# Local attention of a feed-forward block: the mask added by VectorE while it takes the row extremes, instead of by a matrix product

## The chip, the cores and the metric

One core of a Trainium2 chip runs the kernel. The metric is the device time of one execution, in microseconds (us); the time of a kernel is the median of its runs. TensorE, VectorE, ScalarE, GpSimd and SyncE each run their own instruction list in order, and wait for one another by semaphores. In the profile they are PE (with PEld for its weight loads), DVE, ACT, POOL and SP. PSUM (`PS`) is the memory that TensorE writes; `arena`, `small`, `w_last` and the like are tiles in SBUF.

## What is computed

The kernel is a whole decoder: four layers, each with a self-attention, a cross-attention and a feed-forward part, a layer norm after each, on 4 x 256 tokens of width 128. The change touches one of these twelve parts, the feed-forward part of layer 0, which is itself two layers of local attention with a gated feed-forward:

```
# DEPTH = 2 layers, HEADS = 8, DIM_HEAD = 64, WINDOW = 64, QK_SCALE = 8
h = shift_token(x)
q, k, v = split(h @ wqkv)                       # 8 heads of 64
q, k = rotary_xpos(l2norm(q) * qs, l2norm(k) * ksc)
# queries in blocks of 64; each block sees its own 64 keys and the 64 before
sim  = einsum('bhwid,bhwjd->bhwij', bq * QK_SCALE, bk)
sim  = where(mask, -max_float, sim)             # i < j, i > j + 64, or no key
attn = softmax(sim, axis=-1)
x = x + einsum('bhwij,bhwjd->bhwid', attn, bv) @ wo
h = layernorm(shift_token(x)); a, g = split(h @ w1 + b1)
x = x + (a * gelu(g)) @ w2 + b2
```

## The kernel before

`LocalLayers` holds this part. Its unit of work is one batch of one layer, 256 tokens: `N` = 8 units, n = 0 to 7. A unit goes through four steps, and the loop runs in turns (`turns()`), each working on four units at once: `p` projects queries, keys and values, rotates and normalizes them; `q` does scores, softmax and the products with the values; `r` does the output projection, the residual and the statistics of the norm; `z` does the gated feed-forward. There are 11 turns, m = 0 to 10; those with a `q` are m = 1 to 8 (called turns 1 to 8 below), and in turns 3 to 7 all four steps are at work.

Nothing schedules this: the order of each engine's list is written out by hand, in the bodies of `tensor`, `scalar`, `vector` and `gpsimd`, with the four steps interleaved. Semaphores carry the rest.

Within `q`, the eight heads go as four pairs k = 0 to 3, with g = 4n + k counting pairs. A pair has 128 partitions (two heads of 64 queries) and 512 columns, that is four query blocks w = 0 to 3 with 128 keys each. The chain of a pair, with the lines of the profile:

- `scores`: TensorE first writes the mask into the PSUM bank `PS[:, k % 2]` as a product of an identity with `MBK`, a bf16 copy of the mask (L2785), then adds eight products of 64 x 64 x 128 (L2792). The bank is free for it when the exponentials of pair g - 2 are done.
- `maxima`: VectorE takes the negated maximum of each of the four blocks in one instruction over 128 x 512 (L3126), into `nm`.
- `exps`: ScalarE computes exp(s + nm) in four instructions, one a block, from PSUM into `Pr`, each with its sum into `ss` (L2979, an ACTIVATE and a read of the accumulator).
- `reciprocals` on VectorE (L3131), `probabilities` on GpSimd (L3278), `transposes` on TensorE (L2803), `spread` on VectorE (L3138, PSUM to SBUF), `values` on TensorE (L2813), `out` on ScalarE (L2985).

The other names of the prediction: `project` (L2753), `project_v` (L2763) and `turn` (L2776, the transposes of queries and keys) of `p` on TensorE; `rotate` (L3096 to L3098), `sums`, `inverses` (to L3116) and `queries` (L3121) of `p` on VectorE; `square` (L2955), `value` (L2959) and `keys` (L2969) of `p` on ScalarE; `gate_up` (L2861, L2862) and `down` (L2871) of `z` on TensorE; `normal` (L3002) and `gelu` (L3008) of `z` on ScalarE, with a table load before and behind the gelus; `hidden` (L3168) of `z` on VectorE.

A form of the attention that is used in another part of the kernel, `Attention` with a mask (layer 3's cross-attention, 1133 to 1257 us), already adds its mask on VectorE with `tensor_tensor_reduce` (L506, blocks of 256 columns) and lets ScalarE read the result from SBUF (L450).

Of the kernel before, what the change touches and what calls it, by code (L numbers as in the profile page):

```python
# [6 lines left out]
BF16 = mybir.dt.bfloat16  # L7
U8 = mybir.dt.uint8
ALU = mybir.AluOpType
ACT = mybir.ActivationFunctionType  # L10
AX = mybir.AxisListType

P = 128
# [7 lines left out]
class Signal:  # L21
# [3 lines left out]
    def __init__(self, sem, before, per, iters):  # L25
        self.sem, self.before, self.per = sem, before, per
        self.last = before + per * iters
# [2614 lines left out]
def rotary_tables():  # L2642


    f = np.float32
    half = np.arange(0, 64, 2, dtype=f)
    inv = (f(1.0) / f(10000.0) ** (half / f(64))).astype(f)
    t = np.arange(S, dtype=f)
    fr = t[:, None] * inv[None, :]
    fr = np.concatenate([fr, fr], -1).astype(f)  # L2650
    base = ((half + f(0.4 * 64)) / f(1.4 * 64)).astype(f)
    power = ((t - S // 2) / f(32.0)).astype(f)
    scale = (base[None, :] ** power[:, None]).astype(f)
    scale = np.concatenate([scale, scale], -1)
    cos, sin = np.cos(fr).astype(f), np.sin(fr).astype(f)
    sin[:, 0:32] *= -1
    return np.stack([cos * scale * 8, sin * scale * 8, cos / scale, sin / scale], 1).astype(f)


def local_masks():  # L2660


    i, j = np.arange(64)[:, None], np.arange(P)[None, :]
    first = np.where(j <= i, 0.0, NEG)
    later = np.where((j <= i + 64) & (j >= i), 0.0, NEG)
    m = np.stack([first, later, later, later], 1)
    return np.concatenate([m, m], 0).astype(np.float32)


class LocalLayers:  # L2670
# [5 lines left out]
    def __init__(self, c, layers, tables, maskb, spare):  # L2676
        self.c, self.layers, self.tables, self.maskb = c, layers, tables, maskb
        self.x_ready = c.x_ready
        s, n = c.sig, self.N
        self.shifted = s("shifted", 4, 1)  # L2680
        self.tab_ready = s("tab_ready", 1, 1)
        self.mask_ready = s("mask_ready", 1, 1)
        self.bx_ready = s("bx_ready", 1, 1)
        self.p_done, self.ab_done = s("p_done", 4 * n, 1), s("ab_done", 4 * n, 1)
        self.sq_done, self.ssq_used = s("sq_done", 4 * n, 1), s("ssq_used", 4 * n, 1)
        self.qk_sum = s("qk_sum", 4 * n, 1)
        self.sum_ready, self.log_ready, self.root_ready = s("sum_ready", n, 1), s("log_ready", n, 1), s("root_ready", n, 1)
        self.inv_ready = s("inv_ready", n, 1)
        self.qk0_ready, self.qk1_ready = s("qk0_ready", 2 * n, 1), s("qk1_ready", 2 * n, 1)
        self.vp_done, self.v_ev = s("vp_done", 3 * n, 1), s("v_ev", 3 * n, 1)  # L2690
        self.tr_done = s("tr_done", 4 * n, 1)
        self.q_ev, self.k_ev = s("q_ev", 2 * n, 1), s("k_ev", 2 * n, 1)
        self.s_done, self.mx_done, self.e_done = s("s_done", 4 * n, 1), s("mx_done", 4 * n, 1), s("e_done", 4 * n, 1)
        self.r_done, self.pn_done = s("r_done", 4 * n, 1), s("pn_done", 4 * n, 1)
        self.t_done, self.pt_ev = s("t_done", 4 * n, 1), s("pt_ev", 4 * n, 1)
        self.o_done, self.o_ev = s("o_done", 4 * n, 1), s("o_ev", 4 * n, 1)
        self.y_done, self.x1_ready, self.xb_ready = s("y_done", n, 1), s("x1_ready", n, 1), s("xb_ready", n, 1)
        self.x1t_done, self.h2_ready, self.h2_done = s("x1t_done", n, 1), s("h2_ready", n, 1), s("h2_done", n, 1)
        self.var_ready, self.ln_ready, self.rs_ready = s("var_ready", n, 1), s("ln_ready", n, 1), s("rs_ready", n, 1)
        self.n_ready, self.n_done, self.n_ev = s("n_ready", n, 1), s("n_done", n, 1), s("n_ev", n, 1)  # L2700
        self.ag_done, self.g_ready, self.hid_ready = s("ag_done", 3 * n, 1), s("g_ready", 3 * n, 1), s("hid_ready", 3 * n, 1)
        self.f_done = s("f_done", n, 1)
        self.x2_ready, self.x2t_done, self.xs_ev = s("x2_ready", B, 1), s("x2t_done", B, 1), s("xs_ev", B, 1)
        self.z_ready = s("z_ready", 1)
        t = c.take
        self.XH = t(0, 1024)
        self.XI = t(1024, T, P)
        self.BX = t(2048, T, P)
        self.tab = t(3072, 4, 256)
        self.SQ = t(4096, 2, 512)  # L2710
        self.QA = t(5120, 4, 512)
        self.QB = t(7168, 2, 512)
        self.QT, self.KT = t(8192, 4, 256), t(9216, 4, 256)
        self.Pr = t(10240, 3, 512)
        self.PT = t(11776, 2, 512)
        self.OT = t(12800, 4, 256)
        self.X1 = t(13824, 2, P)
        self.XB = t(14080, 4, P)
        self.H2 = t(14592, 256)
        self.HN = t(14848, 4, P)  # L2720
        self.HNT = t(15360, 256)
        self.GE = t(15616, 3, 256)
        self.HD = t(16384, 3, 256)
        self.MBK = t(17152, 256).bitcast(BF16)
        self.V = spare[:, 0:3072].rearrange("p (n f) -> p n f", n=6)
        small = c.small
        self.nm, self.ss, self.ri = (small[:, 16 * i:16 * i + 16].rearrange("p (c w) -> p c w", w=4) for i in range(3))
        self.st, self.mv2, self.sd2, self.rs2 = small[:, 64:76], small[:, 80:84], small[:, 84:86], small[:, 86:88]
        self.nrm, self.nrt, self.ssq, self.inv = (small[:, 96 + 32 * i:128 + 32 * i].rearrange("p (i h) -> p i h", h=8)
                                                  for i in range(4))  # L2730
# [5 lines left out]
    def tensor(self, pe):  # L2736
        c, PS = self.c, self.c.PS
# [41 lines left out]
        def scores(n, k):  # L2779
            g = 4 * n + k  # L2780
            if g >= 2:
                pe.wait_ge(self.e_done.sem, self.e_done.at(0, g - 1))
            if g == 0:
                pe.wait_ge(self.mask_ready.sem, self.mask_ready.at(0, 1))
            pe.matmul(PS[:, k % 2, :], c.IDB[:, :], self.MBK, start=True, stop=False, skip_group_check=True)  # L2785
            if k == 0:
                pe.wait_ge(self.q_ev.sem, self.q_ev.at(0, 2 * n + 2))
                pe.wait_ge(self.k_ev.sem, self.k_ev.at(0, 2 * n + 2))
            for w in range(4):
                for r in range(2):  # L2790
                    rows = slice(64 * r, 64 * r + 64)
                    ins = pe.matmul(PS[rows, k % 2, w * P:(w + 1) * P], self.QT[rows, k, w * 64:w * 64 + 64],  # L2792
                                    self.KT[rows, k, self.KEYS[w]:self.KEYS[w] + P], start=False, stop=True,
                                    skip_group_check=True)
            ins.then_inc(self.s_done.sem, 1)

# [85 lines left out]
        for p, q, r, z in self.turns():  # L2882
            if q is not None:
                scores(q, 0)
# [62 lines left out]
    def scalar(self, a):  # L2947
        c, PS = self.c, self.c.PS
# [23 lines left out]
        def exps(n, k):  # L2972
            g = 4 * n + k
            a.wait_ge(self.mx_done.sem, self.mx_done.at(0, g + 1))
            if g >= 3:
                a.wait_ge(self.t_done.sem, self.t_done.at(0, g - 2))
            for w in range(4):
                s = slice(w * P, (w + 1) * P)
                ins = a.activation(self.Pr[:, g % 3, s], PS[:, k % 2, s], ACT.Exp, bias=self.nm[:, k, w:w + 1],  # L2979
                                   scale=1.0, accum_out=self.ss[:, k, w:w + 1])  # L2980
            ins.then_inc(self.e_done.sem, 1)

        def out(n, k):
# [92 lines left out]
    def vector(self, v):  # L3076
        c, PS = self.c, self.c.PS
# [44 lines left out]
                .then_inc(self.q_ev.sem, 1)  # L3122

        def maxima(n, k):
            v.wait_ge(self.s_done.sem, self.s_done.at(0, 4 * n + k + 1))
            v.tensor_reduce(self.nm[:, k, :], PS[:, k % 2, :].rearrange("p (w j) -> p w j", w=4), AX.X, ALU.max,  # L3126
                            negate=True).then_inc(self.mx_done.sem, 1)

        def reciprocals(n, k):
            v.wait_ge(self.e_done.sem, self.e_done.at(0, 4 * n + k + 1))  # L3130
# [52 lines left out]
        for d, layer in enumerate(self.layers):  # L3183
            for t in range(2):
                for i, sc in enumerate((layer["qs"], layer["ks"])):
# [3 lines left out]
                    v.tensor_tensor(o[:, 64:96], sin[:, 0:32], sc[:, 32:64], ALU.mult)  # L3189
                    ins = v.tensor_tensor(o[:, 96:128], sin[:, 32:64], sc[:, 0:32], ALU.mult)  # L3190
        ins.then_inc(self.tab_ready.sem, 1)
        v.tensor_copy(self.MBK, self.maskb).then_inc(self.mask_ready.sem, 1)
        v.wait_ge(self.tab_ready.sem, self.tab_ready.at(0, 1))
        for p, q, r, z in self.turns():
            if z == self.N - 1:
# [167 lines left out]
def weights(w):  # L3363
# [42 lines left out]
    n = up.shape[1] * 4  # L3406
# [7 lines left out]
    for h in range(16):  # L3414
# [11 lines left out]
           ("L1a_wdt", wdt), ("L1a_bdt", chunks(w["L1_attn_dt_bias"][:, None])[:, :, 0]),  # L3426
           ("L1a_alog", chunks(w["L1_attn_A_log"]).reshape(P, 32)), ("L1a_D", np.stack([np.diag(d) for d in w["L1_attn_D"].reshape(2, P)], 1)),
           ("L1a_wout", chunks(w["L1_attn_W_out"].T))]
    l0f = [("rotary", rotary_tables().reshape(2, P, 4, 64).transpose(1, 0, 2, 3)),
           ("local", local_masks().reshape(P, 512))]  # L3430
    for d in range(2):
        b1 = np.zeros((2, 384), np.float32)
        b1[:, 0:341] = w["L0_ffn_b1"][d].reshape(2, 341)
# [267 lines left out]
```

## Time and profile before

| | us |
|---|---|
| median of three runs | 1398.18 |
| the runs | 1399.21, 1398.18, 1394.5 |
| the profiled execution | 1395.01 |
| its span, first to last instruction | 1393.2 |
| its mean granted TensorE clock | 0.946 of full speed |
| the local part, `p` of the first unit to `z` of the last | 228 to 498 of the span |

The profile is one execution. Its times count from the span's start. A row of the timeline gives the start, the length, the engine, the line and the operation, and in brackets how long the engine sat idle before it and what ended that. An instruction on DVE or ACT can start before the one ahead of it has ended: the distance between two starts is what one costs its engine when the next stands ready, and the length is what a waiting engine sees.

### The profile page before, as it was taken

The numbers are of one execution on the slowest core, as the hardware profiler recorded it, in microseconds if no ns is written. First come the engines' busy times: TensorE is split into PE (matmuls) and PEld (weight loads), VectorE is DVE, ScalarE is ACT, GpSimd is POOL, SyncE is SP. The second block draws the span as 40 slices with busy tenths as digits, with TensorE's granted clock in tenths as the row PEclk, the third lists the DMA queues.
The fourth block names the chain that finished last, engine by engine and source line by source line (L and its number), as shares of the span: only waits on it lengthen the run. The fifth ranks groups of instructions, "written<-read, shape, count | busy, mean of one in ns | idle before, by whom it ended". The sixth has DMA issues, their size and how long they took to land.

```text
span 1393.2 us, 24021 instructions
## 1 busy us (share of the span) xinstructions
PE 1176.2 (84%) x8789; PEld 784.9 (56%) x8789; DVE 880.1 (63%) x2278; ACT 662.6 (48%) x1934; POOL 470.4 (34%) x411
## 2 busy tenths in 40 slices
PE   6999996788888788877789957896889989996995
PEld 4666683465555554332355735554656657764794
DVE  2555658676766468999765776765366657675234
ACT  4655462456555447564256311463543456663221
POOL 0333201444433216776530002403730024443431
PEclk9999998899999989897899988998999999998998
DMA  9100000000000004443000020002630000000693
GB/s 394 67 1 1 1 1 0 1 1 1 1 1 1 1 24 128 124 126 109 0 2 1 1 85 1 1 2 72 174 104 2 2 1 1 1 1 23 227 302 98
DMA packets 32244, 72.77 MB, mean 52 GB/s; under 512 B 4135, under 2 KB 16172, under 8 KB 31552
## 3 DMA queue, kind: packets, MB, share of 16 engines
q1 hardware_dynamic: 29664, 66.97, 15.0%
q0 software_dynamic: 2464, 4.27, 0.9%
q8 instruction: 71, 1.16, 0.3%
q14 instruction: 45, 0.37, 0.1%
HBM read 66.31 MB, written 8.81 MB: 54 GB/s over the span
## 4 chain that ended last, share of the span: by engine, by line
PE 61%; DVE 19%; ACT 6%; issue 5%; POOL 5%; DMA 3%; SPq 0%; DVEq 0%; POOLq 0%; ACTq 0%
PE PS L712 6%; PE PS L341 4%; DVE PS L2561 4%; PE PS L374 4%; PE PS L778 3%; PE PS L354 3%; PE PS L1283 3%; PE PS L383 2%; PE PS L315 2%; DVE arena L2568 2%; PE PS L2763 2%; PE PS L1299 2%; PE PS L313 2%; PE PS L1662 2%; PE PS L85 1%
## 5 line engine op out<-in xcount | busy, mean ns | idle before, releaser
L579 POOL TENSOR_TENSOR arena<-arena,small 128x768 f32<-128x768 f32 (+1 forms) x64 | 107.8, 1684 | 187.6 <-DVE small L521 117.4
L936 DVE TENSOR_REDUCE arena<-PS 128x2 f32<-128x512 f32 (+1 forms) x192 | 108.8, 609 | 57.4 <-PE PS L706 56.3
L870 ACT ACTIVATE arena<-PS 128x512 f32<-128x512 f32 (+1 forms) x192 | 92.3, 532 | 109.0 <-PE PS L712 109.0
L2368 PE MATMUL PS<-arena,w_consts 128*128 128x512 f32 x128 | 84.3, 748 | 34.2 <-DVE arena L2568 32.4
L712 PE MATMUL PS<-arena 32*128 32x256 f32 (+1 forms) x768 | 99.3, 375 | 13.5 <-DVE arena L936 9.3
L706 PE MATMUL PS<-arena 32*128 32x256 f32 (+1 forms) x768 | 96.3, 376 | 2.5 <-DVE arena L936 1.6
L2612 POOL TENSOR_TENSOR arena<-arena 128x512 f32<-128x512 f32 x64 | 80.4, 1272 | 36.7 <-DVE PS L2561 28.4
L712 PEld LDWEIGHTS PS<-arena 32*128 32x128 f32 x768 | 64.8, 188 | 43.1 <-ACT arena L870 31.1
L3264 POOL TENSOR_TENSOR arena<-arena 128x512 f32<-128x512 f32 x32 | 40.6, 1271 | 139.3 <-DVE arena L3098 139.3
L529 DVE COPY arena<-PS 128x768 f32<-128x768 f32 (+1 forms) x64 | 69.5, 1085 | 24.7 <-PE PS L354 24.7
L2561 DVE TENSOR_TENSOR_SCAN PS<-PS,arena 128x512 f32<-128x512 f32 x64 | 78.7, 1230 | 9.0 <-POOL arena L2612 1.4
L2475 ACT ACTIVATE PS<-arena,w_rest 128x255 f32<-128x255 f32 x128 | 54.9, 468 | 45.7 <-DVE PS L2561 37.7
L2368 PEld LDWEIGHTS PS<-arena,w_consts 128*128 128x128 f32 x128 | 23.5, 219 | 80.2 <-DVE arena L2568 75.7
L2979 ACT ACTIVATE arena<-PS,small 128x128 f32<-128x128 f32 x128 | 45.3, 366 | 47.4 <-DVE small L3126 47.3
L354 PE MATMUL PS<-w_consts,arena 128*128 128x128 f32 x448 | 60.2, 274 | 7.4 <-POOL arena L579 5.9
L706 PEld LDWEIGHTS PS<-arena 32*128 32x128 f32 x768 | 60.7, 188 | 7.2 <-DVE arena L936 4.5
L450 ACT ACTIVATE arena<-arena,small 128x256 f32<-128x256 f32 x128 | 63.1, 497 | 0.5 <-DVE small L506 0.5
L506 DVE CUSTOM_DVE_ANT_0 arena<-PS,arena 128x256 f32<-128x256 f32 x128 | 46.6, 420 | 26.4 <-PE PS L341 26.4
L354 PEld LDWEIGHTS PS<-w_consts,arena 128*128 128x128 f32 x448 | 51.7, 141 | 17.3 <-POOL arena L579 11.0
L457 ACT ACTIVATE arena<-PS 128x256 f32<-128x256 f32 x64 | 24.6, 384 | 76.7 <-PE PS L374 76.7
L85 PE MATMUL PS<-blank,IDB 128*128 128x512 bf16 x192 | 50.3, 412 | 12.3 <-DVE arena L2233 12.3
L511 DVE TENSOR_REDUCE small<-PS 128x2 f32<-128x256 f32 x64 | 32.7, 552 | 33.5 <-PE PS L341 33.5
(470 smaller groups left out, 3003.0 us busy)
## 6 DMA issues: line engine op xcount, KB each, us to landing
w_last<-in_L3fw SPq DMA_DIRECT2D x22, 768.0 KB, 5.7
arena<-rows SPq DMA_DIRECT2D x32, 512.0 KB, 4.9
w_last<-in_L2fw SPq DMA_DIRECT2D x23, 312.0 KB, 3.4
w_last<-in_first SPq DMA_DIRECT2D x1, 4917.5 KB, 22.1
w_rest<-in_rest SPq DMA_DIRECT2D x1, 3904.0 KB, 31.4
w_last<-in_last SPq DMA_DIRECT2D x1, 2884.0 KB, 9.6
w_last<-in_first SPq DMA_DIRECT2D x1, 2176.0 KB, 10.2
L2f_sorted<-in_empty SPq DMA_DIRECT2D x1, 1518.0 KB, 25.3
```

The lines of the kernel that those rows point to most:

```text
L85: pe.matmul(c.PS[:, bank, :], c.IDB[:, :], c.blank[:, :], start=True, stop=True, skip_group_check=True)
L354: ins = pe.transpose(PS[:, 4 + r, b:b + P], self.Pr[:, i % 3, r, a:a + P], c.ident)
L450: ins = a.activation(p, PS[:, i % 2 * 2 + r, col:col + n] if self.mask is None else p, ACT.Exp, bias=self.nm[:, i % 3, r, t:t + 1], scale= ...
L529: v.tensor_copy(self.PT[:, i % 2, :, 0:w], PS[:, 4:6, 0:w]).then_inc(self.pt_ev.sem, 1)
L579: g.tensor_tensor(p, p, ri, ALU.mult).then_inc(self.pn_done.sem, 1)
L706: return pe.matmul(PS[:, bank, t * n:(t + 1) * n], self.QP[rows, i % 8, t * P:(t + 1) * P], self.KP[rows, i % 8, t * step:t * step + n], s ...
L712: return pe.matmul(PS[:, 3 + q % 3, t * n:(t + 1) * n], self.KP[rows, i % 8, t * P:(t + 1) * P], self.QP[rows, i % 8, t * step:t * step + ...
L870: a.activation(self.PT[:, q % 8, :], PS[:, 3 + q % 3, 0:2 * n], ACT.Exp).then_inc(self.e_done.sem, 1)
L936: v.tensor_reduce(dst, src, AX.X, ALU.max, negate=True).then_inc(self.mx_done.sem, 1)
L2368: pe.matmul(PS[:, 6, :], c.ident, self.hC[:, g % 3, :], start=(n == 0), stop=(n == self.N - 1), skip_group_check=True).then_inc(self.acc_d ...
L2561: v.tensor_tensor_scan(self.state(g), self.decay(g), self.dB[:, g % 4, :], 0.0, ALU.mult, ALU.add).then_inc(self.sc_ready.sem, 1)
L2612: g.tensor_tensor(two(self.dB[:, k % 4, :]), two(self.dtu[:, b % 2, :]), self.spread(k, 0), ALU.mult)\
```

## The change

The mask product leaves `scores`; the score products now write the bank themselves (`start=True`), and the wait ahead of them is for the maxima of pair g - 2. The tables of queries are negated on the host, so PSUM holds negated scores, and the mask is negated too. In `maxima`, four `tensor_tensor_reduce` instructions a pair, one a block, read a block of scores from PSUM and the mask from SBUF, write their sum to `Pr` and the minimum of it to `nm`. `exps` reads `Pr` in SBUF, with scale -1, and writes it in place. The wait for the transposes of pair g - 3, which frees `Pr`, moves from `exps` to `maxima`. The bf16 copy of the mask and its semaphore go.

```diff
         def scores(n, k):
             g = 4 * n + k
             if g >= 2:
-                pe.wait_ge(self.e_done.sem, self.e_done.at(0, g - 1))
-            if g == 0:
-                pe.wait_ge(self.mask_ready.sem, self.mask_ready.at(0, 1))
-            pe.matmul(PS[:, k % 2, :], c.IDB[:, :], self.MBK, start=True, stop=False, skip_group_check=True)
+                pe.wait_ge(self.mx_done.sem, self.mx_done.at(0, g - 1))
...
-                                    self.KT[rows, k, self.KEYS[w]:self.KEYS[w] + P], start=False, stop=True,
+                                    self.KT[rows, k, self.KEYS[w]:self.KEYS[w] + P], start=True, stop=True,
...
         def exps(n, k):
             g = 4 * n + k
             a.wait_ge(self.mx_done.sem, self.mx_done.at(0, g + 1))
-            if g >= 3:
-                a.wait_ge(self.t_done.sem, self.t_done.at(0, g - 2))
             for w in range(4):
                 s = slice(w * P, (w + 1) * P)
-                ins = a.activation(self.Pr[:, g % 3, s], PS[:, k % 2, s], ACT.Exp, bias=self.nm[:, k, w:w + 1],
-                                   scale=1.0, accum_out=self.ss[:, k, w:w + 1])
+                ins = a.activation(self.Pr[:, g % 3, s], self.Pr[:, g % 3, s], ACT.Exp, bias=self.nm[:, k, w:w + 1],
+                                   scale=-1.0, accum_out=self.ss[:, k, w:w + 1])
...
         def maxima(n, k):
-            v.wait_ge(self.s_done.sem, self.s_done.at(0, 4 * n + k + 1))
-            v.tensor_reduce(self.nm[:, k, :], PS[:, k % 2, :].rearrange("p (w j) -> p w j", w=4), AX.X, ALU.max,
-                            negate=True).then_inc(self.mx_done.sem, 1)
+            g = 4 * n + k
+            v.wait_ge(self.s_done.sem, self.s_done.at(0, g + 1))
+            if g >= 3:
+                v.wait_ge(self.t_done.sem, self.t_done.at(0, g - 2))
+            for w in range(4):
+                s = slice(w * P, (w + 1) * P)
+                ins = v.tensor_tensor_reduce(self.Pr[:, g % 3, s], PS[:, k % 2, s], self.maskb[:, s], 1.0, 3.0e38,
+                                             ALU.add, ALU.min, self.nm[:, k, w:w + 1])
+            ins.then_inc(self.mx_done.sem, 1)
...
-        v.tensor_copy(self.MBK, self.maskb).then_inc(self.mask_ready.sem, 1)
```

The list of TensorE at the second pair of a turn with all four steps. Before: the gate and up products of `z`, the mask product, the scores, then the transposes of the pair ahead.

```order
L2861 MATMUL PS<-arena,w_last 128x256
L2862 MATMUL PS<-arena,w_last 128x256
L2785 MATMUL PS<-arena,IDB 128x512 [waits e_done]
L2792 MATMUL PS<-arena 64x128 x8
L2803 MATMUL PS<-w_consts,arena 128x128 [waits o_ev,pn_done]
```

After:

```order
L2856 MATMUL PS<-arena,w_last 128x256
L2857 MATMUL PS<-arena,w_last 128x256
L2787 MATMUL PS<-arena 64x128 [waits mx_done]
L2787 MATMUL PS<-arena 64x128 x7
L2798 MATMUL PS<-w_consts,arena 128x128 [waits o_ev,pn_done]
```

One product of 512 columns has left TensorE, and the wait has moved to the first score product; all else stands in the order of before.

The list of VectorE at the fourth pair, behind the scaling of the queries (`inverses`). Before:

```order
L3116 TENSOR_TENSOR arena<-arena,small 128x512
L3126 TENSOR_REDUCE small<-PS 128x4 [waits s_done]
L3138 COPY arena<-PS 128x512 [waits o_done,t_done]
L3121 COPY arena<-PS 128x4x128 [waits tr_done]
L3131 RECIPROCAL small<-small 128x4 [waits e_done]
```

After:

```order
L3109 TENSOR_TENSOR arena<-arena,small 128x512
L3124 ISA arena,small<-PS,w_last 128x128 [waits t_done,s_done]
L3124 ISA small 128x1
L3124 ISA arena,small<-PS,w_last 128x128
L3124 ISA small 128x1
L3124 ISA arena,small<-PS,w_last 128x128
L3124 ISA small 128x1
L3124 ISA arena,small<-PS,w_last 128x128
L3124 ISA small 128x1
L3137 COPY arena<-PS 128x512 [waits o_done,t_done]
L3114 COPY arena<-PS 128x4x128 [waits tr_done]
```

One instruction has become four, each with a read of its accumulator behind it (`ISA small 128x1`), ahead of the `spread` of the pair before (L3138, now L3137) and of `queries`.

## Rows read from the trace of the kernel before

**Rows 1.** Busy time in two full turns: PE, PEld, DVE, ACT, POOL; then the clock.
```profile
300.00:360.00 60.00, 50.41 (x430) 33.85 (x428) 41.23 (x100) 35.04 (x107) 24.41 (x21) 1.00 0.00 1
```

**Rows 2.** Timeline, front of turn 4: start, length, instruction, [idle before, releaser].
```profile
335.88 0.58 ACT L3002 ACTIVATE arena<-PS,w_last 128x256 f32<-128x256 f32 x1
...
336.51 0.19 PEld L2861 LDWEIGHTS PS<-arena,w_last 128*128 128x128 f32 x1 [0.27 <-ACT arena L3002]
...
336.90 0.59 PE L2861 MATMUL PS<-arena,w_last 128*128 128x256 f32 x2
...
340.42 0.38 PE L2785 MATMUL PS<-arena,IDB 128*128 128x512 bf16 x1
...
340.72 0.85 PEld L2792 LDWEIGHTS PS<-arena 64*64 64x64 f32 x16 [0.42 <-issue]
```

**Rows 3.** Timeline, middle of turn 4.
```profile
347.71 0.18 DVE L3131 RECIPROCAL small<-small 128x4 f32<-128x4 f32 x1 [2.31 <-ACT arena L2979]
...
350.16 1.41 PEld L2871 LDWEIGHTS PS<-w_last,arena 128*128 128x128 f32 x12 [0.46 <-DVE arena L3168]
```

**Rows 4.** Timeline, end of turn 4.
```profile
359.16 0.68 DVE L3126 TENSOR_REDUCE small<-PS 128x4 f32<-128x512 f32 x1
...
359.76 0.68 DVE L3138 COPY arena<-PS 128x512 f32<-128x512 f32 x1
359.87 0.37 ACT L2979 ACTIVATE arena<-PS,small 128x128 f32<-128x128 f32 x1 [3.70 <-DVE small L3126]
...
362.70 0.42 PEld L2776 LDWEIGHTS PS<-w_consts,arena 128*128 128x128 f32 x4 [1.18 <-ACT arena L2969]
```

**Rows 5.** Timeline of VectorE in layer 3's cross-attention: four masked minima, first and last.
```profile
1181.68 0.42 DVE L506 CUSTOM_DVE_ANT_0 arena<-PS,arena 128x256 f32<-128x256 f32 x1 [0.86 <-PE PS L341]
...
1183.07 0.08 DVE L506 DVE_READ_ACCUMULATOR2_ANT small<- 128x1 f32 x1
```

**Rows 6.** Groups by line and shape, VectorE, sums of two tiles: busy us, mean ns.
```profile
L3096 DVE TENSOR_TENSOR arena<-PS,arena 128x512 f32<-128x512 f32 x32 | 21.9, 684 | 3.8 <-PE PS L2753 3.8
...
L948 DVE TENSOR_TENSOR arena<-PS,small 128x128 f32<-128x128 f32 x24 | 7.0, 291 | 0.8
```

**Rows 7.** Timeline of ScalarE: exponential from PSUM, four from SBUF, and what follows each.
```profile
24.78 0.50 ACT L450 ACTIVATE arena<-PS,small 128x256 f32<-128x256 f32 x1
...
25.23 0.42 ACT L438 ACTIVATE arena<-PS 128x256 f32<-128x256 f32 x1
...
1180.90 0.50 ACT L450 ACTIVATE arena<-arena,small 128x256 f32<-128x256 f32 x1
...
1182.87 0.37 ACT L439 ACTIVATE arena<-PS 128x256 f32<-128x256 f32 x1
```

**Rows 8.** Groups by line, 235 to 500 us: busy us, mean ns; idle before.
```profile
L2785 PE MATMUL PS<-arena,IDB 128*128 128x512 bf16 x32 | 12.8, 400 | 0.0
```

**Rows 9.** Timeline of VectorE ahead of the first unit.
```profile
230.93 0.41 DVE L3192 CAST arena<-w_last 128x512 bf16<-128x512 f32 x1
231.27 0.68 DVE L3096 TENSOR_TENSOR arena<-PS,arena 128x512 f32<-128x512 f32 x1
```

**Rows 10.** Timeline, turn 2, the products of the values.
```profile
290.87 0.30 PEld L2763 LDWEIGHTS PS<-w_last,arena 128*128 128x128 f32 x2 [0.82 <-ACT w_last L2959]
```

**Rows 11.** The chain that ended last, turns 5 and 6: start, length, work.
```profile
381.66 2.27 PE PS L2871 x12
383.93 1.71 PE PS L2763 x2
...
414.77 1.60 PE PS L2871 x12
416.38 0.86 PE PS L2763 x2
```

**Rows 12.** Busy time and clock in the same two places, columns as in Rows 1.
```profile
382.00:386.00 4.00, 4.00 (x24) 2.50 (x24) 3.86 (x14) 2.23 (x11) 1.60 (x2) 0.57 0.03 6
...
415.00:419.00 4.00, 4.00 (x33) 2.63 (x33) 3.90 (x13) 2.93 (x13) 1.71 (x2) 1.00 0.00 0
```

More of the change, by code:

```diff
@@ L2681, in __init__ @@
         self.tab_ready = s("tab_ready", 1, 1)
-        self.mask_ready = s("mask_ready", 1, 1)
         self.bx_ready = s("bx_ready", 1, 1)
@@ L2723, in __init__ @@
         self.HD = t(16384, 3, 256)
-        self.MBK = t(17152, 256).bitcast(BF16)
         self.V = spare[:, 0:3072].rearrange("p (n f) -> p n f", n=6)
@@ L3428, in weights @@
            ("L1a_wout", chunks(w["L1_attn_W_out"].T))]
-    l0f = [("rotary", rotary_tables().reshape(2, P, 4, 64).transpose(1, 0, 2, 3)),
-           ("local", local_masks().reshape(P, 512))]
+    l0f = [("rotary", rotary_tables().reshape(2, P, 4, 64).transpose(1, 0, 2, 3)
+            * np.array([-1, -1, 1, 1], np.float32)[None, None, :, None]),
+           ("local", -local_masks().reshape(P, 512))]
     for d in range(2):
```

## The prediction

> **What bounds the kernel now.** I read the busy time by stretches first. In two full turns of the local part TensorE is busy for 50 of 60 us, VectorE for 41, ScalarE for 35 [rows 1], so no engine is full, and a turn is as long as a chain that changes engines. The chain that ended last says where, and the timeline of one full turn, turn 4, says how tight each place is. Three places matter.
>
> Front: TensorE runs through the scores of the first pair, the projections, gate and up, and the scores of the second pair almost without a gap. It depends on ScalarE at one point: the first gate product waits for `normal` (L3002), which stands behind the first pair's exponentials [rows 2].
>
> Middle: VectorE is idle for 2.31 us until the second pair's exponentials end, then does its reciprocal and what stands behind it up to `hidden`, for which TensorE's `down` waits [rows 3].
>
> End: the fourth pair's maxima stand on VectorE behind `inverses`. ScalarE has waited 3.70 us when they end, runs the four exponentials, then `keys`, and TensorE waits 1.18 us for `keys` before the last transposes of the turn; the next turn's scores follow from those [rows 4].
>
> So a pair's maxima and exponentials are not all alike: those of the fourth pair are on the path whole, those of the first in part, of the second only the exponentials, and the third pair's end in waits for `probabilities` and `project_v` that are longer.
>
> **The change part by part.**
>
> Maxima. The nearest thing in the trace is layer 3's masked minimum over 256 columns: four of them, each with its accumulator read, take 1183.07 - 1181.68 = 1.39 us, and the last read ends 0.08 later [rows 5]. Ours have 128 columns. From 512 to 128 columns a sum of two tiles falls from 684 to 291 ns [rows 6], 0.131 us per 128 columns, so four should take 1.39 - 4 x 0.131 = 0.87 us. The reduction of now occupies VectorE for 359.76 - 359.16 = 0.60 us and is seen 0.68 us after its start [rows 4]; the new set occupies 0.87 and is seen after 0.95. That is 0.27 more in both senses, and 32 x 0.27 = 8.6 us of VectorE in all, most of it beside its idle time.
>
> The row shows that the fixed part of these instructions is mostly hidden: each is 0.42 us long, but the next starts 0.35 after it [rows 5]. The Trainium skill, VectorE: DVE Perf Modes, in its section on the TRN2 errata, speaks against a cut like this one: latency is exposed between instructions, a large tile pays it once and many small tiles each, and it advises tiles of 512 elements and more; its formula for such an fp32 sum is (N + 151) / 0.96 ns. By it, an estimate, four instructions of 128 would take 1.16 us where one of 512 takes 0.69. The row on the distance between starts speaks for less, and the sum below goes by the row.
>
> Exponentials. They now read SBUF. Over 256 columns from PSUM the next instruction starts 25.23 - 24.78 = 0.45 us behind; four from SBUF take 1182.87 - 1180.90 = 1.97 us [rows 7]. The difference, 1.97 - 4 x 0.45 = 0.17 us a pair, does not grow with the columns if it is in the access, so I take 0.17 here too. Bounds: nothing, and 0.17.
>
> Mask products. 32 products, 12.8 us busy [rows 8]. At the second pair of a full turn the product starts at 340.42 and the scores' weights load at 340.72 [rows 2], so at most 0.30 us goes. Part of that is a load that will stand there anyway; 512 columns at 2.4 GHz, the level of a granted clock of 1.00, are 0.21, and I take that. At the other three pairs TensorE waits for something later (`keys`, `probabilities`, `value`), and the product lies in that wait: nothing.
>
> Waits moved. The maxima's wait for the transposes of pair g - 3 costs nothing: TensorE does those before the scores that the maxima need anyway. Nor was TensorE waiting for the bank, since the mask product that carried this wait has no idle time before it [rows 8].
>
> The bf16 copy of the mask: VectorE starts it at 230.93 and the first rotation at 231.27, back to back [rows 9], and everything of the first unit hangs on that rotation: -0.34 us, once.
>
> A full turn (3 to 7). Front: the first exponentials end 0.27 + 0.17 = 0.44 later, `normal` ends at 336.90 instead of 336.46, and the gate product, which needed its weights loaded by 336.90, starts between 0.05 and 0.24 later [rows 2]; I take 0.15. Then the mask product, -0.21. Middle: the second exponentials take 0.17 more, and VectorE and `down` with them. End: 0.27 + 0.17. Together 0.15 - 0.21 + 0.17 + 0.44 = 0.55 us, five times 2.75.
>
> The others. Turn 1 has no `r` or `z`, and GpSimd hides all but the last pair, whose `spread` is late by 0.27. In turn 2 the second pair gives -0.12 (the mask product less 0.09 by which the output projection is late) + 0.17; the third pair is bare here, as TensorE waits 0.82 us for `value`, which stands behind its exponentials [rows 10]: + 0.44; the fourth + 0.27: 0.76 in all. Turn 8 has no `p` that fills the wait at the front: 0.44 - 0.21 + 0.17 + 0.44 = 0.84.
>
> Sum: 0.27 + 0.76 + 2.75 + 0.84 - 0.34 = 4.3 us more.
>
> The clock. In turn 5 the `down` products and the first of `project_v` took 2.27 and 1.71 us, in turn 6 1.60 and 0.86 [rows 11], at a granted clock of 0.57 against 1.00 [rows 12]: the clock fell to its lower level once in five full turns, after the waits in the middle, and cost 1.5 us. The change lengthens these waits and takes a product out of them, so I expect one more such fall: + 1.5. That is a choice; none to four are possible.
>
> **Against the times.** The profiled execution took 1395.0 us, 3.2 below the median of the runs; one run lies beside it, two at 1398 to 1399. The sum of 5.8 gives 1400.8 on the profiled execution and 1404.0 on the median. I take the middle, 1402.4.
>
> **The rivals.**
>
> More falls of the clock. If it falls in four more full turns instead of one, 3 x 1.5 = 4.5 us come on top: 1406.9. For it: TensorE's waits grow in each of these turns. Against it: four of the five came through the same waits at a granted clock of 1.00.
>
> Each minimum pays for itself. If an instruction starts only when the one before has ended, at the 291 ns of the 128-column sum [rows 6], a set takes 4 x 0.291 + 0.08 = 1.24 us until it is seen instead of 0.95: 0.29 more, twice in a full turn, in turn 2 and in turn 8, once in turn 1, 15 times in all: 4.4 us, 1406.8. The distances of [rows 5] speak against it. The rule of VectorE: DVE Perf Modes in the Trainium skill is this case.
>
> Not slower. If ScalarE reads SBUF as fast as PSUM for these 128 columns, and the scores follow the product ahead at once (-0.30), the first pair's 0.27 is absorbed before 336.90, the middle costs nothing, and a full turn is 0.27 - 0.30 = -0.03 us. Turns 1, 2 and 8 then give about 0.27 + 0.34 + 0.24, the start -0.34: + 0.4 in all, and below nothing from the point at which one fall of the clock less comes (-1.5): -1.1, or 1395.5 counted from the middle of the two times as above. For it: the price of reading SBUF comes from rows of another size.
>
> **How the numbers follow.** The forecast has 0.52, and the number of falls spreads it from + 3 to + 8; the clock 0.12; each minimum for itself 0.10; not slower 0.26. A measurement of this kernel tells about 0.3%, 4.2 us, from no change. The forecast gives 0.34 slower and 0.18 within, the two that add to it 0.22 slower, the last 0.19 within and 0.07 faster: 0.56, 0.37 and 0.07. The range goes from 1397 (two us above the profiled execution) to 1408, which takes in the two dearer rivals.
>
> **What would show it.** In the profile after: four minima a pair 0.22 us apart and about 0.95 from the first start to the exponentials; exponentials that follow one another 0.04 us later than they did; ScalarE's wait ahead of the fourth pair's exponentials still ended by VectorE; scores that start 0.1 behind the up product; a granted clock below 1 in the middle of two full turns. The prediction is wrong if the distance of the minima is near 0.3, if the exponentials keep their distance, or if TensorE's waits in the middle go with lower clocks throughout.

## The result, and the profile after

| | before | after |
|---|---|---|
| median of the runs, us | 1396.34 (1394.46 to 1399.21) | 1413.83 (1411.51 to 1415.90) |
| ratio, 95% interval | | 1.011 (1.0084 to 1.0135) |
| span of the profiled execution, us | 1393.2 | 1410.0 |
| mean granted clock of TensorE in it | 0.946 | 0.935 |
| local part in it, us | 282.4 | 292.8 |
| behind the local part, us | 883.3 | 889.2 |

The changed kernel is slower by 17.5 us, and 1413.8 us lies above the range. "Local part" runs from the start of VectorE's first instruction of `LocalLayers` to the start of the last statistics of the norm behind it. Two executions of g1 (1953.94 and 2249.68 us) and one of the kernel before on the same chip (1586.48) were disturbed and are left out of every number below.

The page of the changed kernel:

```profile
span 1410.0 us, 24180 instructions
...
PE 1183.0 (84%) x8757; PEld 791.7 (56%) x8757; DVE 888.1 (63%) x2501; ACT 666.4 (47%) x1934; POOL 469.8 (33%) x411
...
PEclk9999998999997999888899988998999999998998
```

VectorE has 223 instructions more and 8.0 us more busy time, ScalarE 3.8 us more. TensorE lost 32 products and is yet 6.8 us longer busy: it ran at a lower clock. Where that was, the five full turns (3 to 7) tell, each taken from the start of one unit's scores to that of the next. Columns as in [rows 1]; first before, then after:

```profile
301.13:332.64 31.51, 25.93 (x227) 17.61 (x227) 21.45 (x51) 18.96 (x59) 12.79 (x11) 1.00 0.00 1
332.64:364.14 31.50, 25.93 (x227) 17.61 (x227) 21.45 (x51) 18.96 (x59) 12.79 (x11) 1.00 0.01 1
364.14:397.25 33.11, 27.54 (x226) 18.48 (x227) 21.45 (x51) 18.96 (x59) 12.78 (x11) 0.95 0.01 1
397.25:428.75 31.50, 25.93 (x226) 17.60 (x227) 21.46 (x51) 18.96 (x59) 12.89 (x11) 1.00 0.01 1
428.75:459.47 30.72, 25.71 (x225) 17.39 (x225) 21.46 (x51) 18.22 (x57) 12.89 (x11) 1.00 0.00 1
```

```profile
302.03:333.92 31.89, 25.15 (x222) 17.17 (x223) 22.36 (x79) 19.15 (x59) 12.79 (x11) 1.00 0.00 1
333.92:368.45 34.53, 28.02 (x222) 19.62 (x223) 22.62 (x79) 19.61 (x59) 12.78 (x11) 0.90 0.01 1
368.45:401.89 33.44, 26.69 (x222) 18.18 (x223) 22.54 (x79) 19.39 (x59) 12.79 (x11) 0.95 0.01 1
401.89:435.85 33.96, 28.46 (x222) 19.20 (x223) 22.35 (x79) 19.37 (x59) 12.88 (x11) 0.87 0.00 1
435.85:470.18 34.33, 28.39 (x220) 20.00 (x221) 22.63 (x79) 18.86 (x57) 12.87 (x11) 0.88 0.00 1
```

Two things are mixed here. Turn 3 ran at a granted clock of 1.00 in both kernels: 31.51 against 31.89, **+0.38 us**. That is the change's own instructions. Turns 4 to 7 of the changed kernel all hold a stretch at the lower clock level, called a fall below, and take 33.4 to 34.5 us; of before, one turn of five does. A turn without a fall is called clean. Turn 7 is shorter than the others by itself: 30.72 us in the kernel before, clean.

The instructions themselves do what was forecast. VectorE's and ScalarE's timeline at the fourth pair of turn 4, which answers to [rows 4]:

```profile
363.09 0.28 DVE L3124 CUSTOM_DVE_ANT_0 arena<-PS,w_last 128x128 f32<-128x128 f32 x1
363.30 0.08 DVE L3124 DVE_READ_ACCUMULATOR2_ANT small<- 128x1 f32 x1
363.30 0.28 DVE L3124 CUSTOM_DVE_ANT_0 arena<-PS,w_last 128x128 f32<-128x128 f32 x1
...
363.93 0.68 DVE L3137 COPY arena<-PS 128x512 f32<-128x512 f32 x1
364.04 0.40 ACT L2972 ACTIVATE arena<-arena,small 128x128 f32<-128x128 f32 x1 [3.95 <-DVE small L3124]
...
364.44 0.39 ACT L2972 ACTIVATE arena<-arena,small 128x128 f32<-128x128 f32 x1
364.83 0.39 ACT L2972 ACTIVATE arena<-arena,small 128x128 f32<-128x128 f32 x1
```

Minima start 0.21 us apart, the set holds VectorE for 363.93 - 363.09 = 0.84 us, and the first exponential starts 364.04 - 363.09 = 0.95 after the first minimum (forecast 0.87 and 0.95). ScalarE's wait is still ended by VectorE, and its exponentials follow one another 0.39 us apart.

What is new is what TensorE's waits became. The timeline of TensorE in the middle of turn 4 and ahead of turn 5, first before, then after:

```profile
349.06 0.66 PE L2803 MATMUL PS<-w_consts,arena 128*128 128x128 f32 x4 [1.81 <-POOL arena L3278]
...
362.70 0.66 PE L2776 MATMUL PS<-w_consts,arena 128*128 128x128 f32 x4 [0.94 <-ACT arena L2969]
...
364.14 1.09 PE L2792 MATMUL PS<-arena 64*64 64x128 f32 x16 [0.56 <-ACT arena L2969]
```

```profile
351.84 1.10 PE L2798 MATMUL PS<-w_consts,arena 128*128 128x128 f32 x4 [2.16 <-POOL arena L3276]
...
367.02 0.66 PE L2774 MATMUL PS<-w_consts,arena 128*128 128x128 f32 x4 [1.08 <-ACT arena L2964]
368.45 1.52 PE L2787 MATMUL PS<-arena 64*64 64x128 f32 x16 [0.78 <-ACT arena L2964]
```

The wait for the second pair's `probabilities` grew from 1.81 to 2.16 us, and the wait of the transposes for `keys` from 0.94 to 1.08. The one ahead of the next turn's scores grew from 0.56 to 0.78: by 0.22, as the mask product that used to stand in it is gone. Behind each of these waits the same instructions take longer: four transposes (L2798) 1.10 us instead of 0.66, sixteen score products (L2787) 1.52 instead of 1.09. The windows around both places in the changed kernel (the clock is the third number from the end):

```profile
348.00:351.80 3.80, 1.69 (x18) 0.85 (x16) 1.60 (x5) 3.20 (x11) 2.30 (x2) 1.00 0.01 2
351.80:355.40 3.60, 3.56 (x17) 3.56 (x18) 3.57 (x18) 2.23 (x10) 1.27 (x1) 0.53 0.02 5
...
364.70:368.40 3.70, 1.89 (x24) 1.35 (x24) 1.38 (x3) 3.10 (x11) 1.04 (x1) 1.00 0.00 0
368.40:371.60 3.20, 3.15 (x21) 2.40 (x22) 1.48 (x9) 0.62 (x3) 0.00 (x0) 0.59 0.00 0
```

TensorE is busy for 1.69 of 3.80 and for 1.89 of 3.70 us, still at a clock of 1.00; then it works almost without a gap at 0.53 and 0.59, near its lower level (1.2 GHz). In the chain that ended last of the changed kernel these stretches stand as its dear rows (start, length, work). The first row, from the clean turn 3, is there to compare with the second:

```profile
319.56 1.60 PE PS L2866 x12
...
353.37 2.33 PE PS L2866 x12
...
368.45 1.52 PE PS L2787 x16
...
371.02 1.60 PE PS L2751 x2
```

### The profile page after: what moved, and what is told of

Its sections match the earlier page's. It is cut to its first block, busy times and chain, and to the rows that moved or that the text cites. A ratio compares the mean times of both kernels' runs of the same rounds, so it can differ in the third digit from the quotient of the medians.

```text
span 1410.0 us, 24180 instructions
## 1 busy us (share of the span) xinstructions
PE 1183.0 (84%) x8757; PEld 791.7 (56%) x8757; DVE 888.1 (63%) x2501; ACT 666.4 (47%) x1934; POOL 469.8 (33%) x411
## 3 DMA queue, kind: packets, MB, share of 16 engines
q8 instruction: 71, 1.16, 0.3%
## 4 chain that ended last, share of the span: by engine, by line
PE 61%; DVE 18%; ACT 7%; issue 5%; POOL 5%; DMA 3%; SPq 0%; DVEq 0%; POOLq 0%; ACTq 0%
PE PS L712 6%; PE PS L341 4%; DVE PS L2561 4%; PE PS L374 4%; PE PS L354 3%; PE PS L778 3%; PE PS L1283 3%; PE PS L383 2%; PE PS L315 2%; ACT arena L2972 2%; DVE arena L2568 2%; PE PS L1662 2%; PE PS L1299 2%; PE PS L313 2%; PE PS L2761 1%
## 5 line engine op out<-in xcount | busy, mean ns | idle before, releaser
L712 PE MATMUL PS<-arena 32*128 32x256 f32 (+1 forms) x768 | 98.6, 373 | 13.9 <-DVE arena L936 8.8
L2972 ACT ACTIVATE arena<-arena,small 128x128 f32<-128x128 f32 x128 | 49.8, 390 | 54.8 <-DVE small L3124 54.7
```

Of the source, the lines that this page charges most:

```text
L712: return pe.matmul(PS[:, 3 + q % 3, t * n:(t + 1) * n], self.KP[rows, i % 8, t * P:(t + 1) * P], self.QP[rows, i % 8, t * step:t * step + ...
L2972: ins = a.activation(self.Pr[:, g % 3, s], self.Pr[:, g % 3, s], ACT.Exp, bias=self.nm[:, k, w:w + 1], scale=-1.0, accum_out=self.ss[:, k, ...
```

## The experiments

Each kernel was compared with the kernel before on the same chip. "Local" is the length of the local part in its profiled execution, "clock" the median over a kernel's executions of the mean granted clock in each.

| kernel | median us | ratio (95%) | clean full turn | full turns with a fall | local | clock |
|---|---|---|---|---|---|---|
| before | 1396.3 to 1400.6, by chip | 1 | 31.50 | 1 of 5 | 282.4 | 0.941 to 0.944 |
| after | 1413.83 | 1.0110 (1.0084 to 1.0135) | 31.89 | 4 of 5 | 292.8 | 0.933 |
| e1, with a product of zeros | 1410.04 | 1.0087 (1.0056 to 1.0119) | none | 5 of 5 | 295.2 | 0.938 |
| e2, product removed alone | 1405.49 | 1.0036 (1.0019 to 1.0054) | 31.28 | 2 of 5 | 285.9 | 0.935 |
| e3, exponentials from PSUM | 1415.63 | 1.0110 (1.0093 to 1.0127) | 31.56 | 2 of 5 | 285.4 | 0.929 |
| e4, delay behind local | 1414.45 | 1.0095 (1.0075 to 1.0116) | 31.50 | 3 of 5 | | 0.939 |
| f1, before with waits filled | 1394.53 | 0.9964 (0.9950 to 0.9978) | 31.50 | 0 of 5 | 278.7 | 0.947 |
| f2, after with waits filled | 1399.62 | 0.9996 (0.9984 to 1.0007) | 31.89 | 0 of 5 | 281.7 | 0.948 |
| f3, f1 and an earlier mask product | 1393.12 | 0.9951 (0.9934 to 0.9967) | 31.28 | 0 of 5 | 276.4 | 0.949 |
| f4, after, started later | 1413.84 | 1.0105 (1.0083 to 1.0127) | 31.90 | 4 of 5 | 294.3 | 0.931 |
| g1, after, middle filled | 1406.46 | 1.0062 (1.0038 to 1.0087) | 31.90 | 4 of 5 | 288.4 | 0.940 |
| g2, after, end filled | 1406.95 | 1.0062 (1.0039 to 1.0085) | 31.90 | 3 of 5 | 289.7 | 0.942 |
| g3, after once more | 1412.86 | 1.0085 (1.0052 to 1.0118) | none | 5 of 5 | 300.1 | 0.934 |

Counts of falls and local parts belong to one execution each. The profiled one of e3 was its fastest (1404.56), far below its median.

**e1: the changed kernel with a product of zeros where the mask product stood**

```diff
                 pe.wait_ge(self.mx_done.sem, self.mx_done.at(0, g - 1))
+            keep_warm(c, pe, k % 2, 1)
             if k == 0:
```

> The changed kernel, with a product of the same shape as the mask product (identity times zeros, 128 x 512) ahead of each pair's scores, which then overwrite it; nothing else differs. Theory A (the change took work out of TensorE, so its clock falls in the waits of nearly every turn, and most of the loss is that): the falls go again, turns 3 to 7 take about 32 us each instead of 33.4 to 34.5, the local part is 5 to 8 us shorter than in the changed kernel, and the whole takes 1400 to 1407. Theory B (the loss is the longer minima and exponentials, and the clock falls because the waits are longer, whatever TensorE does ahead of them): the whole stays at 1413 to 1416, since the product adds 0.2 us at the second pair.

TensorE has its product back, and the clock still fell in all five turns; 1410.04 us lies between what the two theories gave. So the missing product is not the whole cause: the longer chains bring falls with the product in place.

**e2: the kernel before without the mask product**

```diff
-            if g == 0:
-                pe.wait_ge(self.mask_ready.sem, self.mask_ready.at(0, 1))
-            pe.matmul(PS[:, k % 2, :], c.IDB[:, :], self.MBK, start=True, stop=False, skip_group_check=True)
...
-                                    self.KT[rows, k, self.KEYS[w]:self.KEYS[w] + P], start=False, stop=True,
+                                    self.KT[rows, k, self.KEYS[w]:self.KEYS[w] + P], start=True, stop=True,
```

> The kernel before with the mask product left out, so that the scores are not masked; VectorE's single maximum and ScalarE's exponentials from PSUM stay. Theory A: TensorE's clock falls in more turns than before (one of five there), and the kernel is not faster, 1397 to 1405. Theory B: the product was worth 0.2 us a turn, the clock stays, and the kernel takes 1394 to 1396, a little less than before.

Two windows of e2, a clean turn and turn 6:

```profile
302.15:333.43 31.28, 25.07 (x223) 17.25 (x223) 21.46 (x51) 18.93 (x59) 12.78 (x11) 1.00 0.00 1
395.98:429.97 33.99, 28.00 (x223) 19.64 (x223) 21.64 (x51) 19.05 (x59) 12.88 (x11) 0.90 0.00 1
```

This kernel only leaves work out. Its clean turn is 31.50 - 31.28 = 0.22 us shorter, which is the term that the prediction gave the product. It is nonetheless 1405.49 - 1399.84 = 5.6 us slower than the kernel before on its chip, with a mean granted clock of 0.935 against 0.941: less work on TensorE, and a lower clock. Its two turns with falls lie between the 1 and 3 that the code of before shows (e4), and the part behind the local one took 890.9 us in its profile, so how much of the 5.6 us stands in the local part is not shown.

**e3: the changed kernel with exponentials that read PSUM**

```diff
-                pe.wait_ge(self.mx_done.sem, self.mx_done.at(0, g - 1))
+                pe.wait_ge(self.e_done.sem, self.e_done.at(0, g - 1))
...
-                ins = a.activation(self.Pr[:, g % 3, s], self.Pr[:, g % 3, s], ACT.Exp, bias=self.nm[:, k, w:w + 1],
+                ins = a.activation(self.Pr[:, g % 3, s], PS[:, k % 2, s], ACT.Exp, bias=self.nm[:, k, w:w + 1],
...
-           ("local", -local_masks().reshape(P, 512))]
+           ("local", np.zeros((P, 512), np.float32))]
```

> The changed kernel with the exponentials reading the scores in PSUM, as before, and the bank held until they are done; the mask table is zeros, so the scores are not masked; the four minima and the missing mask product stay. If SBUF costs ScalarE 0.04 us an exponential, as read, a turn without a fall of the clock is 0.3 to 0.35 us shorter than in the changed kernel (31.89 us in turn 3). Theory A: the falls stay, 1408 to 1413. Theory B: the loss shrinks in proportion to the exponentials' share, to about 1405.

```profile
300.93:332.49 31.56, 25.09 (x223) 17.24 (x223) 22.36 (x79) 18.65 (x59) 12.80 (x11) 1.00 0.00 1
```

Against 31.89 that is 0.33 us a turn for reading SBUF: 0.06 up to the second pair's scores, 0.14 from there to the fourth's and 0.13 in the rest. Against e2's 31.28, where one reduction stands for the four minima, it is 0.28 for the minima. The time as a whole did not follow: the falls came in this kernel too.

**e4: the kernel before with 12.9 us of work on VectorE behind the local part**

```diff
         v.wait_ge(self.z_ready.sem, self.z_ready.at(B - 1, 1))
+        for _ in range(15):
+            link(v.tensor_tensor(self.SQ[:, 0, :], self.maskb, self.maskb, ALU.max))
```

> The kernel before with some 11 us of VectorE work put in behind the local part, where everything that follows waits for it; the local part itself is unchanged. It tells where the 5.9 us come from that the changed kernel loses behind the local part, in code that is the same. If where the later parts stand in time decides in which of their waits the clock falls, they lose or gain several us against a plain shift, and the whole differs from before plus the delay by 2 to 6 us. If the later loss has another cause, the later parts take what they took before, and the whole is before plus the delay to within 1 us.

The 15 instructions took 12.89 us and the kernel became 14.6 us longer. This later start of everything behind cost 1.7 us by itself, which the interval of the ratio (2.9 us to either side) does not tell from nothing. The profiled execution taught something else: its local code is that of before, and yet the clock fell in turns 3, 4 and 6 (32.65, 33.16, 33.12 us). How often it falls differs from one execution to the next.

**f1, f2: both kernels with products of zeros in TensorE's waits.** The same edit in both:

```diff
+        def warm(z, n, late):
+            if z is not None:
+                if not late:
+                    pe.wait_ge(self.hid_ready.sem, self.hid_ready.at(0, 3 * z + 2))
...
+            keep_warm(c, pe, 6, n)
...
                 scores(q, 2)
+                if p is not None:
+                    warm(z, 5, False)
                 transposes(q, 1)
...
+                if q is not None:
+                    warm(z, 2, True)
                 turn(p, 0)
+                if q is not None:
+                    keep_warm(c, pe, 6, 2)
                 turn(p, 1)
...
                 turn(p, 2)
+                if q is not None:
+                    keep_warm(c, pe, 6, 3)
                 turn(p, 3)
```

> The kernel before with TensorE's waits filled: products of zeros (128 x 512) into a bank that is free there, five ahead of the second pair's transposes, and 2, 2 and 3 in the gaps between the transposes of queries and keys at the end of a turn; they change no result and are to be done when the waited-for work comes. With the clock held, turns 3 to 7 take 31.5 to 31.9 us each, turns 1 and 2 lose their falls too, and the local part is 1 to 4 us shorter than before. If the clock falls for another cause than TensorE's waits, turns of 33 us remain.

> The changed kernel with the same filling. If most of the local loss is the clock falling in these waits, turns 3 to 7 take 31.9 to 32.2 us each, the local part comes within 4 us of the filled kernel of before (five turns at 0.39 and the shorter effects of turns 1, 2 and 8), and the whole is 6 to 11 us under the changed kernel. If the loss is in the lengths of the minima and exponentials, it stays, and the whole stays at 1411 to 1416.

A full turn of f1 and one of f2, and TensorE in the middle of that of f2:

```profile
330.80:362.30 31.50, 28.26 (x235) 18.61 (x239) 21.45 (x51) 18.96 (x59) 12.79 (x11) 1.00 0.01 1
```

```profile
332.68:364.57 31.89, 27.63 (x232) 18.16 (x235) 22.36 (x79) 19.17 (x59) 12.78 (x11) 1.00 0.00 1
```

```profile
347.11 1.03 PE L85 MATMUL PS<-blank,IDB 128*128 128x512 bf16 x4 [0.16 <-issue]
349.11 0.66 PE L2798 MATMUL PS<-w_consts,arena 128*128 128x128 f32 x4 [0.97 <-POOL arena L3294]
```

TensorE waits 0.97 instead of 2.16 us, the transposes take 0.66 again, and no full turn of either kernel shows a fall. In turns 3 to 6 the products cost nothing, as they lie in the waits: the turns are 31.50 and 31.89 us, as the clean ones without them (turn 7 of f1 took 30.98 against 30.72). What is left between the two local parts is the change's own price, 281.74 - 278.65 = 3.1 us. The times differ by 1399.62 - 1394.53 = 5.1 us; where the other 2.0 lie is not shown.

**f3: f1, with the second pair's mask product moved ahead of the first pair's scores**

```diff
-        def scores(n, k):
+        def masks(n, k):
...
+        def scores(n, k):
+            if k != 1:
+                masks(n, k)
+            if k == 0:
+                masks(n, 1)
```

> A version that may beat both: the kernel before, filled in the same way, with the second pair's mask product moved ahead of the first pair's scores, where TensorE waits for the keys. In a turn without a fall the product is then off the path, as it was where it was left out (31.28 us instead of 31.50), so the local part should be 1 to 2 us shorter than in the filled kernel of before, and the whole 2 to 6 us under before, if the later parts take no more for standing elsewhere in time.

The turn is 31.28 us, as in e2, with the mask products still there: the 0.22 us was to be had without the change, by the order alone. With 1393.12 us this kernel beats both.

**f4: the changed kernel, its local part 1.4 us later**

```diff
         v.wait_ge(self.x_ready.sem, self.x_ready.at(0, 2))
+        for _ in range(2):
+            link(v.tensor_tensor(self.SQ[:, 0, :], self.maskb, self.maskb, ALU.max))
```

> The changed kernel with some 1.5 us of VectorE work ahead of the local part, where all of it waits. If the falls in four of the five full turns go with where the turns stand in time, their number changes by two or more, and the whole moves by 3 us or more beside the 1.5. If the longer waits alone bring them, the turns of the changed kernel come again, four of five above 33 us, and the whole is 1413 to 1417.

The count stayed: falls in turns 4 to 7, and 1413.84 us. A start 1.4 us later did not take the falls away; no other shift was tried.

**g1, g2, g3: the changed kernel with the middle alone filled (the 5 products), with the end alone filled (the 2, 2 and 3), and as it is**

> The changed kernel with the filling of the middle wait alone (five products of zeros ahead of the second pair's transposes). Filled in both places it took 1399.6 us, unfilled 1413.8. If the middle wait is where the clock falls, the falls between 350 and 356 us of a turn go, those at the end of a turn stay, and the whole takes 1402 to 1408; if the end of the turn is the place, it stays above 1409.

> The changed kernel with the filling of the gaps at the end of a turn alone (2, 2 and 3 products among the transposes of queries and keys). If both places take part, this too gives back a part, 1402 to 1409, and the two parts add up to about the 14 us that both give; if one place starts the falls of the other, one of the two runs gives nearly all of it.

> The changed kernel itself, on the same chip as the two above. If its falls come in every execution, the profile again shows three to five of the turns 3 to 7 above 33 us, not the same ones, and the whole is 1411 to 1416.

The same two stretches of turn 4 in g1 and in g2, the turn's front and its middle:

```profile
332.00:338.00 6.00, 5.65 (x42) 3.73 (x43) 3.06 (x13) 2.48 (x11) 0.01 (x1) 0.72 0.01 4
350.00:356.00 6.00, 5.45 (x40) 3.50 (x40) 5.86 (x25) 3.80 (x14) 2.58 (x3) 1.00 0.01 3
```

```profile
334.00:340.00 6.00, 6.00 (x55) 4.31 (x52) 4.24 (x16) 4.09 (x12) 2.20 (x2) 1.00 0.02 4
350.00:356.00 6.00, 5.55 (x37) 3.89 (x37) 5.86 (x25) 3.15 (x12) 2.48 (x3) 0.72 0.01 3
```

Through all five full turns it is the same: with the middle filled, the clock falls only at the end of a turn and the front of the next (at 332, 394 and 432 us); with the end filled, only in the middle (at 351, 416 and 450). The changed kernel without filling has three falls in either place in its profiled execution. Each filling takes away the falls behind its own wait, and not the others. Both together (f2) take away all. So in these executions each place brought its own falls. By the medians each filling alone gave back a little under half (6.4 and 5.9 us against g3), but the intervals of the three ratios overlap, so it is the places of the falls that show this, not the times.

## Why the prediction was wrong

**The prices of the instructions held.** Set of minima 0.84 and 0.95 us (0.87 and 0.95). That is 0.24 more than the reduction in both senses, not 0.27: the exponentials of before start 359.87 - 359.16 = 0.71 after it [rows 4], where the prediction took 0.68, its length. Four exponentials from SBUF hold ScalarE for 1.56 us (304.12 to 305.68) and four from PSUM for 1.39 (334.49 to 335.88 before): 0.17 a pair, as forecast. The mask product was 0.22 a full turn (0.21). The rival in which each minimum pays for itself is out: the starts lie 0.21 us apart. The Trainium skill, VectorE: DVE Perf Modes, in its section on the TRN2 errata, says that many small tiles pay the SBUF latency each. The trace agrees that the four minima hold VectorE longer than one reduction (0.84 us against 0.60), but the estimate by its formula, 1.16 us for the four, does not fit, as minima of 0.28 us overlap.

**A clean full turn** costs +0.38 (forecast +0.55): the mask product -0.22 (31.50 to e2's 31.28), the minima +0.28 (to e3's 31.56), SBUF +0.33 (to 31.89). The starts of the scores of the second and the fourth pair tell where the 0.61 behind e2 stands; turn 3 of e2 first (from 302.15), then of the changed kernel (from 302.03):

```profile
310.02 1.09 PE L2789 MATMUL PS<-arena 64*64 64x128 f32 x16
...
324.38 1.09 PE L2789 MATMUL PS<-arena 64*64 64x128 f32 x16
```

```profile
309.99 1.09 PE L2787 MATMUL PS<-arena 64*64 64x128 f32 x16
...
324.49 1.09 PE L2787 MATMUL PS<-arena 64*64 64x128 f32 x16
```

The front takes 7.96 us instead of 7.87, + 0.09 (forecast 0.15); the stretch between the two 14.50 instead of 14.36, + 0.14 (forecast 0.17); the rest of the turn 9.43 instead of 9.05, + 0.38 (forecast 0.44). All three terms came, each a little smaller. Over the five turns f2 less f1 gives 1.84 us (forecast 2.75), over the rest of the local part 1.25 (forecast 1.55). The sum of 4.3 stands against 3.1.

**The step that failed** is the clock: "I expect one more such fall: + 1.5". Local in the filled kernels is 278.65 and 281.74, so the falls that the filling takes away cost 282.43 - 278.65 = 3.8 us before and 292.77 - 281.74 = 11.0 us after: +7.2 instead of +1.5. The step was wrong in two ways:

- In number. The five full turns of the changed kernel hold six falls, those of before one: two in turn 4, one in turn 5, and three in turns 6 and 7, one of which lies across the end of turn 6:

```profile
420.00:422.00 2.00, 2.00 (x11) 1.83 (x10) 1.97 (x9) 1.76 (x9) 0.33 (x1) 0.54 0.00 0
...
432.00:434.00 2.00, 1.82 (x19) 1.30 (x17) 0.51 (x3) 1.96 (x8) 1.04 (x1) 0.50 0.00 0
...
454.00:456.00 2.00, 1.52 (x7) 1.52 (x8) 2.00 (x9) 0.60 (x1) 1.21 (x2) 0.58 0.00 0
```

The changed code showed falls in 4, 5 and 4 of 5 full turns (after, g3, f4), the code of before in 1 and 3 (before, e4). The argument against the rival "more falls", that four of five turns came through the same waits, took one execution for a property of the kernel.

- In place. The prediction looked at the middle alone. The wait for `keys` and the one ahead of the scores bring falls of their own (g1), three of the six here, and the trace of before already had one at the end of turn 2, and one in turn 8:

```profile
299.00:302.00 3.00, 2.57 (x24) 1.96 (x22) 0.69 (x1) 0.60 (x1) 0.55 (x1) 0.75 0.00 0
...
474.00:478.00 4.00, 3.27 (x16) 3.27 (x17) 1.87 (x6) 2.01 (x10) 0.68 (x1) 0.57 0.00 0
```

The price of a single fall held: turn 5 of the changed kernel, with one, took 33.44 - 31.89 = 1.55 us more than a clean one (forecast 1.5). The five full turns together (302.03 to 470.18) lost 168.15 - 158.81 = 9.3 us against f2's (300.79 to 459.60), about 1.6 for each of the six.

The mask product at the other three pairs was put at nothing, since it lies in a wait. In a clean turn that is so. But the wait ahead of the scores was 0.56 us with it and is 0.78 without, and e2, which takes it out at all four pairs and changes nothing else on the path, is 5.6 us slower at a lower mean clock. Work that hides in a wait of TensorE was not free to remove.

**The rest.** The span grew by 16.8 us: 10.3 in the local part (3.1 + 7.2), 0.5 ahead of it, 5.9 behind it, where the code is the same and the prediction had no term. There, too, the difference is stretches at a lower clock; one piece of layer 3, before and after:

```profile
1046.00:1071.60 25.60, 22.89 (x292) 14.93 (x291) 17.70 (x44) 8.26 (x24) 0.00 (x0) 1.00 0.01 2
```

```profile
1058.30:1086.80 28.50, 25.78 (x292) 16.72 (x291) 17.80 (x44) 8.25 (x23) 0.00 (x0) 0.88 0.01 1
```

The same instructions, 2.9 us more. This does not follow from the change alone: the part behind took 883.0 us in g3, which is the changed kernel, and up to 890.9 in e2. The local part varies too: in g3 it was 300.1, that is 17.7 above the 282.4 of before. On the other chips the kernel before had medians of 1398.9 to 1400.6 instead of 1396.3, and by the medians the change cost 13.9 us (g3) to 17.5. On the chip of f1 to f4, filling took 6.0 us off the kernel before; f4 less its delay of 1.4 stands 12.8 above f2. By these times falls cost 12.8 - 6.0 = 6.8 us more, and the filled kernels differ by 5.1, of which the local parts show 3.1. Why the part behind differs from one execution to the next stays open, and so does what decides in a single turn: turn 3 of the changed kernel came through a wait of 2.15 us without a fall, and turn 4 fell after 2.16.

**The other rivals.** "More falls of the clock" named the mechanism, at a chance of 0.12. Its sum for the local part, 4.3 + 4 x 1.5 = 10.3 us, is what these two executions measured, but by luck: 4.3 stands for a measured 3.1 and 6.0 for 7.2, since it kept one fall a turn, in one place. That 1413.8 us lies so far above its 1406.9 comes from outside the local part. "Not slower" is out: SBUF has its price and the maxima theirs.

## What to carry to other kernels

Where TensorE waits often and shortly, price a change twice: by its clean stretch, and by what the longer or emptier waits do to the granted clock, with every place counted at which the trace of before already shows a fall. Work that hides in such a wait can hold the clock up, so removing it can cost time. Products of zeros into an unused bank in these waits tell both apart, and may be worth keeping: they gave about 13 us here to the changed kernel (f4 less its delay, against f2) and 6 to the one before.

## What was not expected

- A kernel that only leaves work out is slower (e2, 1.0036), and one that only adds idle-time products is faster (f1, 0.9964).
- The same local code has 1 or 3 full turns with a fall in two executions, and the changed code's local part took 292.8 and 300.1 us. A local comparison of two profiles holds only for stretches at the same granted clock.
- The code behind the local part is the same in every kernel, and yet took 883.0 to 890.9 us.
